# Graph network on one core: the sum of the maxima stage in PSUM, and an early fill of its gather ring

**Trace summary.** The page is one execution under the profiler, slowest core; times in us unless marked ns, Lnnn a source line. Parts: engine busy times, 40 slices in busy tenths (PEclk is TensorE's granted clock), DMA queues, the critical chain, the costliest instruction groups (busy, mean ns, idle before and its releaser), DMA issues. The chain is left out here.

```text
span 2297.0 us, 39054 instructions
## 1 busy us (share of the span) xinstructions
PE 1833.9 (80%) x9826; PEld 1458.1 (63%) x9826; DVE 1852.4 (81%) x4282; ACT 1551.4 (68%) x2749; POOL 1562.3 (68%) x1477
## 2 busy tenths in 40 slices
PE   3999978988889886889999986898998995555553
PEld 3777766776677674566666655777777774444443
DVE  4999977777777775899999996667666666888887
ACT  2566646777777774888888873444444445999998
POOL 4777737777777775888888855777777773333333
PEclk9999989999999997999999988999999998555555
DMA  2666656777777665555555525766665655999997
GB/s 83 196 209 208 207 193 201 243 219 217 219 210 226 197 211 178 167 181 181 183 181 181 179 85 204 231 210 216 211 203 192 208 194 197 402 403 402 401 400 310
DMA packets 210847, 513.53 MB, mean 224 GB/s; under 512 B 44776, under 2 KB 94126, under 8 KB 210796
## 3 DMA queue, kind: packets, MB, share of 16 engines
q1 hardware_dynamic: 92072, 225.96, 30.9%
q10 hardware_dynamic: 62276, 199.50, 22.4%
q0 software_dynamic: 56448, 87.51, 13.7%
HBM read 387.04 MB, written 192.50 MB: 252 GB/s over the span
## 5 line engine op out<-in xcount | busy, mean ns | idle before, releaser
L447 POOL DMA_INDIRECT mg<-max_rows,ptr x392 | 428.0, 1092 | 151.2 <-issue 114.3
L447 POOL DMA_INDIRECT ag<-agg_rows,ptr x392 | 392.9, 1002 | 136.7 <-issue 114.6
L804 PE MATMUL p_ps_a<-w_dst,p_xt_sb 128*128 128x256 f32 x1568 | 383.6, 401 | 68.2 <-ACT p_xt_sb L823 68.2
L804 PEld LDWEIGHTS p_ps_a<-w_dst,p_xt_sb 128*128 128x128 f32 x1568 | 307.7, 201 | 119.4 <-ACT p_xt_sb L823 69.1
L1234 PE MATMUL q_ps_h<-q_xt,w_h 128*128 128x512 f32 x1176 | 324.8, 412 | 54.1 <-DVE an L1315 53.7
L481 PE MATMUL ps_y<-ident,th 128*128 128x128 f32 (+1 forms) x784 | 189.4, 422 | 167.2 <-ACT th L1397 134.2
L447 POOL DMA_INDIRECT b_xs_sb<-x,src_cols x196 | 271.7, 1386 | 72.2 <-issue 65.5
L481 PEld LDWEIGHTS ps_y<-ident,th 128*128 128x128 f32 (+1 forms) x784 | 151.5, 220 | 204.9 <-DVE r_res L1444 180.7
L1234 PEld LDWEIGHTS q_ps_h<-q_xt,w_h 128*128 128x128 f32 x1176 | 209.0, 191 | 102.2 <-issue 66.5
L447 POOL DMA_INDIRECT xs<-in_x,src_cols x196 | 220.0, 1123 | 59.7 <-issue 59.4
L1264 ACT ACTIVATE hs<-q_ps_h,wb_col 128x512 f32<-128x512 f32 (+1 forms) x148 | 101.5, 686 | 211.5 <-PE q_ps_h L1237 211.5
(11 more groups left out here) (148 smaller groups left out, 4185.2 us busy)
## 6 DMA issues: line engine op xcount, KB each, us to landing
x_ring<-x SPq DMA_DIRECT2D x194, 512.0 KB, 6.2
p_x<-in_x SPq DMA_DIRECT2D x97, 512.0 KB, 4.5
x<-yo ACTq DMA_DIRECT2D x97, 512.0 KB
out<-r_yo ACTq DMA_DIRECT2D x97, 512.0 KB, 6.5
h_t<-hs ACTq DMA_DIRECT2D x73, 512.0 KB, 3.0
ht<-h_t SPq DMA_DIRECT2D x73, 512.0 KB, 7.1
max_rows<-rows ACTq DMA_DIRECT2D x49, 512.0 KB, 3.1
agg_rows<-b_rows_sb ACTq DMA_DIRECT2D x49, 512.0 KB, 2.6
```

Of the source, the lines that this page charges most:

```text
L447: nc.gpsimd.indirect_dma_start(out=dest[:, w.slot(4), j, :], out_offset=None, in_=table, in_offset=bass.IndirectOffsetOnAxis(ap=cols[:, w. ...
L804: mm = nc.tensor.matmul(ps_a[0:n, w.slot(2), j, :], xt[:, w.slot(2), c, j * P:j * P + n], w_dst[:, c, :], start=(c == 0), stop=(c == C - 1))
```

**Starting point.**

| what | value |
|---|---|
| median of 3 runs | 2308.69 us (2307.03 to 2311.48) |
| the profiled execution: time, span | 2298.97 us, 2297.0 us |
| busy in the span: PE, DVE, ACT, POOL | 1833.9, 1852.4, 1551.4, 1562.3 us |
| maxima node stage: first and last gather start | 336.9 us, 883.2 us |
| GpSimd's idle time before the first gather of the stage | 32.01 us |
| busy in the 552 us from 338 to 890: PE, DVE, ACT, POOL | 465.0, 406.6, 401.4, 427.0 us |

**Reference program.**

```python
x_src = x[src]; x_dst = x[dst]
theta_x = (x_dst - x_src) @ theta_w.T + theta_b
phi_x = x_src @ phi_w.T + phi_b
e = relu(theta_x + phi_x)
out = segment_max(e, dst, num_segments=N)
out = where(isfinite(out), out, 0.0)          # 0 for a node without edges
x = layernorm(x + out)                        # the first layer's result
...                                           # second layer: circular correlation, segment sum, batch norm, tanh
```

**Modification.** The sum of `add_max` goes back to the PSUM slot that it read, in place of an SBUF tile `total`, and `relu_add` reads it there. TensorE may therefore write that slot again only after `relu_add` (`p_res`) instead of after the sum (`p_sum`). `mg` is allocated earlier, so that GpSimd fills all four slots with the large negative number behind its last gather of the edge stage; ScalarE's fills begin with the fifth tile, and the first four gathers wait for GpSimd's fills.

```diff
--- before.py
+++ after.py
@@ -504,6 +504,8 @@
         p_x = ring_sems("p_x")
         p1_mem = ExitStack()
         p1_x = sb("p1_x", [P, 4, J, D], at=p1_mem)
+        mg = sb("mg", [P, 4, J, D], at=p1_mem)
+        p_first = sem("p_first")
         a_src = ring_sems("a_src")
         a_cap = ring_sems("a_cap")
         a_st = ring_sems("a_st")
@@ -553,6 +555,8 @@
                     gather(x, b_x, xs, src_cols, w, a_src)
 
                 unrolled(ET, [(0, gather_src)])
+                for k in range(4):
+                    nc.gpsimd.memset(mg[:, k, :, :], -HUGE).then_inc(p_first, 1)
 
             @block.sync
             def _(sp):
@@ -751,10 +755,8 @@
         p_y = sem("p_y")
         mem = ExitStack()
         with mem, nc.Block() as block:
-            mg = sb("mg", [P, 4, J, D], at=mem)
             no_edges = sb("no_edges", [P, J, D], at=mem)
             xt = sb("p_xt_sb", [P, 2, C, TILE], at=mem)
-            total = sb("total", [P, 2, J, D], at=mem)
             res = sb("res", [P, 4, J, D], at=mem)
             yo = sb("yo", [P, 4, J, D], at=mem)
             s6 = sb("s6", [P, 2, J, 6], at=mem)
@@ -770,7 +772,10 @@
                 b_max = nc.gpsimd.to_reg(EP - 1)
 
                 def gather_max(w):
-                    pool.wait_ge(p_clear, w.t + 1)
+                    if w.t < 4:
+                        pool.wait_ge(p_first, w.t + 1)
+                    else:
+                        pool.wait_ge(p_clear, w.t - 3)
                     gather(max_rows, b_max, mg, ptr, w, p_mg)
 
                 unrolled(NT, [(0, gather_max)])
@@ -797,7 +802,7 @@
 
                 def project(w):
                     n = TP if w.last else P
-                    need(pe, p_sum, w.t - 1)
+                    need(pe, p_res, w.t - 1)
                     pe.wait_ge(p_xtc, (w.t + 1) * C)
                     for j in range(J):
                         for c in range(C):
@@ -812,6 +817,8 @@
                 act.wait_ge(phase_init, 2)
 
                 def clear(w):
+                    if w.base is None and w.t < 4:
+                        return
                     need(act, p_sum, w.t - 3)
                     nc.scalar.activation(mg[:, w.slot(4), :, :], no_edges[:, :, :], ACT.Copy).then_inc(p_clear, 1)
 
@@ -857,15 +864,14 @@
                     n = TP if w.last else P
                     landed(dve, p_mg, w, J)
                     dve.wait_ge(p_a, w.t + 1)
-                    need(dve, p_res, w.t - 1)
-                    v.tensor_tensor(out=total[0:n, w.slot(2), :, :], in0=mg[0:n, w.slot(4), :, :],
+                    v.tensor_tensor(out=ps_a[0:n, w.slot(2), :, :], in0=mg[0:n, w.slot(4), :, :],
                                     in1=ps_a[0:n, w.slot(2), :, :], op=ALU.add).then_inc(p_sum, 1)
 
                 def relu_add(w):
                     n = TP if w.last else P
                     dve.wait_ge(p_sum, w.t + 1)
                     need(dve, p_y, w.t - 3)
-                    v.scalar_tensor_tensor(out=res[0:n, w.slot(4), :, :], in0=total[0:n, w.slot(2), :, :], scalar=0.0,
+                    v.scalar_tensor_tensor(out=res[0:n, w.slot(4), :, :], in0=ps_a[0:n, w.slot(2), :, :], scalar=0.0,
                                            in1=p1_x[0:n, w.slot(4), :, :], op0=ALU.max, op1=ALU.add).then_inc(p_res, 1)
 
                 def statistics(w):
```

**Outcome.** New time over old: 0.9827, so faster.

| | before | after |
|---|---|---|
| median, us (lowest to highest) | 2307.86 (2304.83 to 2311.48) | 2266.77 (2262.00 to 2270.39) |
| ratio, with its 95% interval | | 0.9827 (0.9807 to 0.9846) |
| first to last gather of the maxima stage, us | 336.9 to 883.2: 546 | 339.9 to 850.2: 510 |

The kernel is 41 us faster; by the interval it is 35 to 45 us. The forecast was 2274 us. The last row of the table is of one profiled execution each, 2297.0 and 2268.4 us long, so 28.6 us apart. Of the 36 us of the stage, 3.0 went again because the first gather came later in the second one, and 4.4 behind the last gather (1418.2 us against 1413.8). That part is not touched by the change, and it took 1413.8 to 1420.3 us in the six profiles of this case, so the 4.4 us are put down to its spread.

What follows compares the result with a forecast made beforehand. GpSimd, issuing the maxima stage's gathers, was taken as the bound. Holds 36 us plus early fill 1.5 less 3 given back made 34.5, so 2308.7 - 34.5 = 2274 us, range 2265 to 2292.

Steps and rivals of the forecast that it cites:

- GpSimd's pace as the bound: Maxima stage: 428.0 us of gathers plus 114.3 us of issue make 542 of 546 us from first to last gather.
- The size of the holds: Maxima stage gathers: 36 us above 1.00 us each, from gathers held inside relu-and-add; nearly all expected to leave the path.
- The early fill: Start of maxima stage: fills out of the first gather's way, about 1.5 us; GpSimd's memsets in edge-stage idle time cost nothing.
- What TensorE was to give back: Maxima stage: TensorE's next projection waits for relu-and-add, about 1.5 us later; 3 us more VectorE waiting allowed.
- The sum: Whole kernel: 36 + 1.5 - 3 = 34.5 us gained, from 2308.7 to 2274 us.
- the allowance: Maxima stage: 3 us allowed for VectorE waiting longer for TensorE's projection.
- The rival with a slower end: Maxima stage: later PSUM release on TensorE's path in about half of 98 tiles, 74 us, about 2345 us; slower 0.04.

**Why the prediction was right, and where its terms were off.**

The main cause: in the kernel before, `relu_add` read both operands from SBUF, and a GpSimd gather that started while it ran was held until it was nearly over: 78 of 392 gathers, 36.8 us in all, and none in the changed kernel. GpSimd paces the maxima node stage, so the holds counted in full. With the sum left in PSUM, its slot released later, and no early fill, the kernel took 2268.3 us against 2305.9 (ratio 0.9825, 0.9801 to 0.9850), the gathers' busy time fell from 428.0 to 391.8 us and the mean gather from 1.09 to 1.00 us. When the changed kernel's `relu_add` read the node rows in SBUF in place of the sum in PSUM, and so two SBUF operands again (the result lacks the sum), with the sum still written to PSUM and all waits kept, the gathers took 432.7 us again and the whole 2307.7 us, the time of the kernel before (ratio 1.0019, 1.0003 to 1.0035). When the old `relu_add` read the projection in PSUM in place of the node rows (the result lacks these), with the sum still in SBUF, they took 392.2 us, and the whole 2266.5 us.

- **GpSimd's pace as the bound** (said: 428 us busy and 114 us of issue fill the 546 us from the first gather to the last). Right: with the gathers 36 us shorter, that stretch went from 546 to 510 us. What lies behind the last gather took 1418.2 us in the changed kernel's profile against 1413.8, within the 1413.8 to 1420.3 us that it took in six profiles. Behind the first gather, nearly all of GpSimd's idle time was issue gaps before and after (114.3 and 112.4 us).
- **The size of the holds** (said: 428.0 - 392 x 1.00 = 36 us, nearly all of it to go). Right: 428.0 became 392.2 us, so 35.8 went. The Trainium skill, page "SBUF — State Buffer", section "Who interferes with whom", says that a VectorE instruction with two SBUF inputs contends with a GpSimd instruction that reads SBUF. The trace agrees: 1.87 us for a gather, which reads its row numbers (`ptr`) from SBUF, that started inside `relu_add` with both operands in SBUF, 1.00 us inside `relu_add` with one operand in PSUM.
- **The early fill** (said: about 1.5 us at the first gather, and that GpSimd's memsets cost nothing). The first gather came 0.69 us after the stage's start instead of 2.52, so 1.8 us sooner. But the memsets are not free of effect: they took 3.65 us in a row, and in the three profiles with the fill a VectorE instruction beside them took 4.2 to 4.4 us, where its like take 0.27 and the longest in the three profiles without the fill took 0.52. This hold did not reach the end of the edge stage: from the start of that stage's last gather to the start of the maxima stage there were 30.0, 30.6 and 32.3 us with the fill, and 30.7, 32.6 and 33.9 without. In the changed kernel's own profile the maxima stage began at 339.22 us, against 334.43 before; 3.3 us of this lie ahead of the memsets (the edge stage's last gather started at 306.95 against 303.69), and the other 1.5 lie within that spread. With the fill alone the kernel took 2303.5 us against 2304.7 (ratio 0.9997, 0.9982 to 1.0012), so neither side of it can be seen in the time. There the gathers were also held 5.5 us longer in all (433.5 us busy against 428.0), more than the 1.8 us at the first gather; the reason stays open. So what the 1.8 us are worth where no gather is held is not shown by a run.
- **What TensorE was to give back** (said: 3 us for the later release of PSUM). This term was mis-sized: VectorE's wait for the projection, which was to grow by 3 us, fell from 15.1 to 11.9 us. TensorE's weight loads waited for `relu_add` 4.8 us in three instances, and its matmuls 2.4 us in two. The matmuls' wait for ScalarE's copies fell from 68.2 to 27.2 us, while their wait for the node rows to be loaded grew from 12.5 to 27.4. None of this reached GpSimd's gathers, which still ran at 1.30 us each with their issue gap.
- **The sum**: 36 + 1.8 = 37.8 us without the allowance, 41 us measured with an interval of 35 to 45. The 3 us between them are inside the measurement and were not traced to anything; the two kernels in which `relu_add` read PSUM and that had no early fill gained 38 us each. The forecast of 34.5 us was low by the 3 us that were to be given back, and by these 3. The rival with a slower end (2345 us, the release of PSUM on TensorE's path in half of the tiles) had 3 instances in 98 tiles.

**What to carry to other kernels.**

Where GpSimd's DMA issue paces a stage, look in the timeline for gathers that are longer than the common one, and for what VectorE was doing when they started; times the excess by their number. An operand that already lies in PSUM is worth reading there if it makes a two-SBUF-operand VectorE instruction into a one-SBUF-operand one. The reading itself cost VectorE nothing here (`relu_add` took 1.193 us on the mean before and 1.191 after). The price to look at is the later release of the PSUM slot; here the engine that refills it waited 2.4 to 4.8 us for that, and none of it reached GpSimd. Work put into another engine's idle time can still hold a neighbour: look at the neighbour's instructions beside it.

**What the runs showed of the hardware.**

Two things go beyond what was forecast. A gather was held only if it started while the instruction with two SBUF operands ran, or at most 0.014 us ahead of it, and then by the rest of that instruction less about 0.13 us, in every one of the 247 held gathers of three profiles: one that started 1.00 us before its end took 0.87 us longer, one that started 0.47 us before it 0.34 us longer, and one already under way when it began took its usual 0.99 us. The VectorE instruction was not held in turn: it took 1.187 to 1.226 us all 98 times in the kernel before, where 75 such gathers were under way when it began. And four GpSimd memsets in a row (3.65 us) let no VectorE instruction of the one-hot form (TENSOR_SCALAR, SBUF to SBUF) finish in between: one that started 0.5 to 0.6 us ahead of the first memset, during the gather before it, ended 4.2 to 4.4 us after its start, 0.1 us behind the last memset. The Trainium skill, page "SBUF — State Buffer", section "Who interferes with whom", says that a VectorE instruction in a mode with two ports contends with GpSimd, and that the later of the two is blocked for the whole of the other's instruction. The trace agrees as to the hold, and here it went on over four of them; that the one-hot form runs in such a mode is not shown by a run.
